# Three first-layer chunks as three rounded matmuls each, and four slot sums in one operation

**Trace summary.** The page is one execution under the profiler, slowest core; times in us unless marked ns, Lnnn a source line. Parts: engine busy times, 40 slices in busy tenths (PEclk is TensorE's granted clock), DMA queues, the critical chain, the costliest instruction groups (busy, mean ns, idle before and its releaser), DMA issues.

```text
span 1761.3 us, 27261 instructions
## 1 busy us (share of the span) xinstructions
PE 1690.2 (96%) x6808; PEld 1278.6 (73%) x6808; DVE 1551.7 (88%) x5159; ACT 1270.4 (72%) x4315; POOL 1393.8 (79%) x1044
## 2 busy tenths in 40 slices
PE   0699999999999999999999999999999999999998
PEld 0376777777777777777777777777777777777773
DVE  0688999999999999999999999999999999999981
ACT  1477777777777777777777777777777777777772
POOL 7399988888888888888888888888888867766770
PEclk9999999999999999999999999999999999999999
DMA  4422221221222222122122212212221221222000
GB/s 112 160 64 64 82 62 61 81 78 46 81 81 62 61 81 80 44 81 81 60 63 81 78 46 81 81 58 65 82 78 45 81 79 54 64 79 75 2 1 1
DMA packets 84369, 119.47 MB, mean 68 GB/s; under 512 B 13201, under 2 KB 34321, under 8 KB 84082
## 3 DMA queue, kind: packets, MB, share of 16 engines
q1 hardware_dynamic: 75586, 112.73, 19.9%
q0 software_dynamic: 8192, 4.21, 1.7%
q10 hardware_dynamic: 432, 0.79, 0.1%
HBM read 109.29 MB, written 8.39 MB: 67 GB/s over the span
## 4 chain that ended last, share of the span: by engine, by line
PE 88%; POOL 8%; issue 2%; DVE 1%; DMA 1%; ACT 0%; ACTq 0%; POOLq 0%; SPq 0%; DVEq 0%
PE ps L516 25%; PE ps L515 25%; PE ps L514 25%; PE ps L504 12%; POOL emb L223 3%; POOL scaled L230 2%; POOL scaled L233 1%; PE ps L508 1%; PE ps L578 1%; POOL fold L238 1%; DVE acc L440 1%; PE ps L572 0%; PE ps L573 0%; DMA x_rep<-x_by_field 0%; ACT scaled L303 0%
## 5 line engine op out<-in xcount | busy, mean ns | idle before, releaser
L303 ACT ACTIVATE scaled<-ps,emb 128x128 f32<-128x128 f32 x4096 | 1171.0, 372 | 393.4 <-PE ps L516 388.1
L440 DVE SCALAR_TENSOR_TENSOR acc<-ps,emb,acc 128x128 f32<-128x128 f32 x3328 | 964.0, 343 | 57.1 <-PE ps L516 42.8
L514 PE MATMUL ps<-w_lo,p_hi 128*128 128x512 f32 x2048 | 904.4, 442 | 7.0 <-DVE acc L440 3.5
L516 PE MATMUL ps<-w_hi,p_lo 128*128 128x512 f32 x2048 | 804.7, 393 | 0.0
L515 PE MATMUL ps<-w_hi,p_hi 128*128 128x512 f32 x2048 | 803.0, 392 | 0.0
L230 POOL TENSOR_TENSOR scaled<-scaled 128x1024 f32<-128x1024 f32 x256 | 614.0, 2399 | 234.0 <-ACT scaled L303 232.8
L514 PEld LDWEIGHTS ps<-w_lo,p_hi 128*128 128x128 f32 x2048 | 385.7, 188 | 152.3 <-issue 61.8
L515 PEld LDWEIGHTS ps<-w_hi,p_hi 128*128 128x128 f32 x2048 | 385.1, 188 | 134.3 <-issue 59.7
L516 PEld LDWEIGHTS ps<-w_hi,p_lo 128*128 128x128 f32 x2048 | 384.6, 188 | 83.5
L233 POOL TENSOR_TENSOR scaled<-scaled 128x512 f32<-128x512 f32 x256 | 333.2, 1302 | 20.1
L504 PE MATMUL ps<-z,w_in 128*128 128x512 f32 x512 | 263.0, 597 | 58.3 <-DVE z L401 58.3
(11 more groups left out here) (42 smaller groups left out, 284.4 us busy)
## 6 DMA issues: line engine op xcount, KB each, us to landing
x_rep<-x_by_field SPq DMA_DIRECT2D x381, 256.0 KB, 3.8
x_by_field<-x_t SPq DMA_DIRECT2D x128, 64.0 KB
emb<-table,ids_sb POOLq DMA_INDIRECT x256, 2.4
scaled<-filt SPq DMA_DIRECT2D x1, 2048.0 KB, 12.1
t_w<-w_top SPq DMA_DIRECT2D x2, 512.0 KB
x_rep<-x_by_field ACTq DMA_DIRECT2D x3, 256.0 KB, 4.8
w_in<-filt SPq DMA_DIRECT2D x1, 384.0 KB, 3.5
w_in<-filt_t SPq DMA_DIRECT2D x1, 384.0 KB, 3.7
```

The source lines that it names most:

```text
L303: one = nc.scalar.activation(scaled[:, g % 3, H_BANK * c + j, :], ps[:, A_AT + n % A_RING, j * N2:(j + 1) * N2], ACT.Copy, scale=field_sca ...
L440: nc.vector.scalar_tensor_tensor(to, ps[:, D_AT + n % D_RING, j * N2:(j + 1) * N2], field_scalar(g, H_BANK * (A_BANKS + c) + j), before, A ...
L514: nc.tensor.matmul(to, p_hi[:, t % 2, cols], w1_lo[:, c, :], start=True, stop=False)
L516: return nc.tensor.matmul(to, p_lo[:, t % 2, cols], w1_hi[:, c, :], start=False, stop=True)
```

**Timings so far.**

| what | value |
|---|---|
| median of three runs | 1762.48 us |
| the profiled execution: its own time / span of the trace | 1763.09 us / 1761.3 us |
| TensorE (PE) busy | 1690.2 us, 96% |
| VectorE (DVE) busy | 1551.7 us, 88% |
| ScalarE (ACT) busy | 1270.4 us, 72% |
| GpSimd (POOL) busy | 1393.8 us, 79% |
| chain that ended last | PE 88%, POOL 8%, issue 2%, DVE 1%, DMA 1% |
| mean granted clock of TensorE | 0.998 of full speed |

**Reference program.**

```python
e = stack([tbl_f[ids[:, f]] for f in range(32)], axis=1)     # (1024, 32, 32)
# two layers; x0 = prev = e at first
z = einsum('bhd,bmd->bhmd', x0, prev).reshape(b, h * m, d)
cur = relu(einsum('bpd,pn->bnd', z, W))                      # 128 outputs
# the sums over d of both layers, beside dense_ctx, go into the perceptron
h = relu(concat([sum_d(cur1), sum_d(cur2), dense_ctx]) @ W_top1 + b_top1)
y = relu(h @ W_top2 + b_top2) @ W_top3
```

**Change tried.** From tile 2 on, the first three chunks of the first layer are split into a rounded high part (ScalarE) and the rest (GpSimd for chunk 0, VectorE for chunks 1 and 2), and each goes through TensorE as three rounded matmuls in place of one float32 matmul; chunk 3 stays float32 and is now first in order. The two chains of a slot end in a PSUM bank and in `even`, and are merged and summed once for four slots; GpSimd folds the four column groups of that sum once per block. The places of the operations within a tile are set anew.

```diff
-L1_AT = {10: 0, 12: 1, 14: 2}
-L1_END = {0: 3, 2: 4}
+L1_AT = {10: 3, 13: 1, 15: 2}
+L1_END = {0: 0, 2: 4}
+L1_ORDER = (3, 1, 2, 0)
-Z1_AT = {0: 0, 2: 1, 8: 2, 10: 3, 12: 4}
-HALF_AT, R_AT, RELU_AT = 14, 15, 3
-TURN_AT = 7
+Z1_AT = {0: 0, 2: 1, 3: 2, 6: 3, 7: 4}
+LOW_AT = {9: 1, 11: 2}
+HI_AT = {4: 0, 6: 1, 7: 2}
+LOW_AFTER = {2: 0}
+HALF_AT, HALF_LOW_AT, R_AT, RELU_AT = 10, 13, 14, 3
+TURN_AT = 12
...
+            def z1_low(t, n):                                  # GpSimd
+                pool.wait_ge(z1_hi_ready, SPLIT * (t - SPLIT_FROM) + n + 1)
+                nc.gpsimd.tensor_tensor(z1_lo[:, n, :], z1[:, n, :], z1_hi[:, n, :].bitcast(F32),
+                                        ALU.subtract).then_inc(z1_lo_pool, 1)
...
+            def fold_sum2(k):                                  # GpSimd, once per block
+                wide = sum2_wide[:, k % 2, :]
+                pool.wait_ge(summed, T_BLOCK * (k + 1))
+                nc.gpsimd.tensor_tensor(wide[:, 0:2 * P], wide[:, 0:2 * P], wide[:, 2 * P:4 * P],
+                                        ALU.add).then_inc(sum2_folded, 1)
+                pool.wait_ge(sum2_folded, 2 * k + 1)
+                nc.gpsimd.tensor_tensor(wide[:, 0:P], wide[:, 0:P], wide[:, P:2 * P],
+                                        ALU.add).then_inc(sum2_folded, 1)
...
+            def z1_high(t, n):                                 # ScalarE
+                act.wait_ge(z1_ready, Z1_OPS * t + n + 1)
+                if t > SPLIT_FROM:
+                    act.wait_ge(l1_chunks, SHIFTS * (t - 1) + L1_ORDER.index(n) + 1)
+                nc.scalar.activation(z1_hi[:, n, :], z1[:, n, :], ACT.Copy).then_inc(z1_hi_ready, 1)
...
+            def z1_low(t, n):                                  # VectorE
+                dve.wait_ge(z1_hi_ready, SPLIT * (t - SPLIT_FROM) + n + 1)
+                nc.vector.tensor_tensor(z1_lo[:, n, :], z1[:, n, :], z1_hi[:, n, :].bitcast(F32),
+                                        ALU.subtract).then_inc(z1_lo_dve, 1)
...
-            def merge(g):
-                dve.wait_ge(mac, MACS * (g + 1))
-                nc.vector.tensor_tensor(chains_end(g), chains_end(g), acc[:, g % 2, 0, :],
+            def merge(t):
+                dve.wait_ge(mac, MACS * D_TILE * (t + 1))
+                nc.vector.tensor_tensor(ps[:, T_BANK, :], ps[:, T_BANK, :], even[:].rearrange("p s n -> p (s n)"),
                                         ALU.add).then_inc(merged, 1)
...
-                    if g and q == 1:
-                        merge(g - 1)
-                    if g and q == 3:
-                        sum2(g - 1)
+                    if t and dd == 0 and q == 1:
+                        merge(t - 1)
+                    if t and dd == 0 and q == 5:
+                        sum2(t - 1)
...
+                if n < SPLIT and t >= SPLIT_FROM:              # TensorE
+                    pe.wait_ge(z1_hi_ready, SPLIT * (t - SPLIT_FROM) + n + 1)
+                    nc.tensor.matmul(ps[:, L1_BANK, :], w0_lo[:, n, :], z1_hi[:, n, :], start=first, stop=False)
+                    nc.tensor.matmul(ps[:, L1_BANK, :], w0_hi[:, n, :], z1_hi[:, n, :], start=False, stop=False)
...
+                    nc.tensor.matmul(ps[:, L1_BANK, :], w0_hi[:, n, :], z1_lo[:, n, :],
+                                     start=False, stop=False).then_inc(l1_chunks, 1)
```

More of the change, by code:

```diff
@@ L39 @@
 TURNS = 4
+SPLIT = 3
+LOW_POOL = 1
+SPLIT_FROM = 2
 Z1_OPS = SHIFTS + 1
@@ L51 @@
 STEPS = D_TILE * A_BANKS
-L1_AT = {10: 0, 12: 1, 14: 2}
-L1_END = {0: 3, 2: 4}
+L1_AT = {10: 3, 13: 1, 15: 2}
+L1_END = {0: 0, 2: 4}
+L1_ORDER = (3, 1, 2, 0)
 P_AT, SUM1_AT = 4, 5
-Z1_AT = {0: 0, 2: 1, 8: 2, 10: 3, 12: 4}
-HALF_AT, R_AT, RELU_AT = 14, 15, 3
-TURN_AT = 7
+Z1_AT = {0: 0, 2: 1, 3: 2, 6: 3, 7: 4}
[4 more added lines that the diff above has]
+TURN_AT = 12
 SUM2_AT = 8
+FOLD2_AFTER = 1
 def build_dlrm(nc, ctx_t, ids, tables, w_top1, b_top1, w_top2, b_top2, w_top3, filt0, filt0_t, mask0, filt1, ident, out):
@@ L79, in build_dlrm @@
         z1 = sb("z1", [P, SHIFTS + 1, COLS], F32)
+        z1_hi = sb("z1_hi", [P, SPLIT, COLS], F32R)
+        z1_lo = sb("z1_lo", [P, SPLIT, COLS], F32R)
+        w0_hi = sb("w0_hi", [P, SPLIT, N1], F32R)
+        w0_lo = sb("w0_lo", [P, SPLIT, N1], F32R)
         half_hl = sb("half_hl", [P, COLS], F32R)
@@ L90, in build_dlrm @@
         acc = sb("acc", [P, 2, 2, N2], F32)
+        even = sb("even", [P, D_TILE, N2], F32)
         sum1_wide = sb("sum1_wide", [P, 2, COLS], F32)
-        sum2_rows = sb("sum2_rows", [P, 2, N2], F32)
+        sum2_wide = sb("sum2_wide", [P, 2, COLS], F32)
         sums = sb("sums", [P, 2, BATCH], F32)
@@ L112, in build_dlrm @@
         s2_ps = ps[:, L1_BANK, 0:P]
-        def chains_end(g):
-            return ps[:, T_BANK, P * (g % 2):P * (g % 2 + 1)]
         ids_in = sem("ids_in")
@@ L131, in build_dlrm @@
         r_ready = sem("r_ready")
+        z1_hi_ready = sem("z1_hi_ready")
+        z1_lo_pool = sem("z1_lo_pool")
+        z1_lo_dve = sem("z1_lo_dve")
         half_hi = sem("half_hi")
@@ L152, in build_dlrm @@
         summed = sem("summed")
+        sum2_folded = sem("sum2_folded")
         s2_turned = sem("s2_turned")
@@ L254, in _ @@
                 fold_products(g)
+                if g % D_TILE in LOW_AFTER and g // D_TILE + 2 < TILES:
+                    z1_low(g // D_TILE + 2, LOW_AFTER[g % D_TILE])
                 if g < BLOCK_SLOTS // 2:
@@ L267, in _ @@
                     fold_sum1(g // BLOCK_SLOTS)
+                if g % BLOCK_SLOTS == FOLD2_AFTER and g > BLOCK_SLOTS:
+                    fold_sum2(g // BLOCK_SLOTS - 1)
+            fold_sum2(BLOCKS - 1)
         @block.scalar
@@ L274, in _ @@
             nc.scalar.activation(w0_lhh[:], w0_in[:, 0, SHIFTS, :], ACT.Copy).then_inc(w0_hi_ready, 1)
+            nc.scalar.activation(w0_hi[:], w0_in[:, 0, 0:SPLIT, :], ACT.Copy).then_inc(w0_hi_ready, 1)
             act.wait_ge(ctx_loaded, 16 * 6)
@@ L334, in _ @@
                         take_sum2(block_of(t) - 1)
+                    if step in HI_AT and t + 2 < TILES:
+                        z1_high(t + 2, HI_AT[step])
                     if step == HALF_AT and t + 2 < TILES:
@@ L363, in _ @@
             nc.vector.tensor_tensor(w0_sum, w0_sum, w0_in[:, 1, :, :], ALU.add).then_inc(w0_ready, 1)
-            dve.wait_ge(w0_hi_ready, 1)
+            dve.wait_ge(w0_hi_ready, 2)
+            nc.vector.tensor_tensor(w0_lo[:], w0_sum[:, 0:SPLIT, :], w0_hi[:].bitcast(F32),
+                                    ALU.subtract).then_inc(w0_lo_ready, 1)
             nc.vector.scalar_tensor_tensor(w0_lhh[0:64, :], w0_lhh[0:64, :].bitcast(F32), mask[0:64, :],
@@ L396, in z1_chunk @@
                 dve.wait_ge(rep_in[t % 2], 16 * REPS * (t // 2 + 1))
-                if t >= 1 and n < SHIFTS:
-                    dve.wait_ge(l1_chunks, SHIFTS * (t - 1) + n + 1)
+                if t > SPLIT_FROM and n < LOW_POOL:
+                    dve.wait_ge(z1_lo_pool, LOW_POOL * (t - SPLIT_FROM - 1) + n + 1)
+                elif t > SPLIT_FROM and n < SPLIT:
+                    dve.wait_ge(z1_lo_dve, (SPLIT - LOW_POOL) * (t - SPLIT_FROM - 1) + n - LOW_POOL + 1)
+                elif t >= 1 and n < SHIFTS:
+                    dve.wait_ge(l1_chunks, SHIFTS * (t - 1) + L1_ORDER.index(n) + 1)
                 elif t >= 1:
@@ L438, in multiply_add @@
                     before = acc[:, g % 2, chain, :]
-                to = chains_end(g) if q == MACS - 1 else acc[:, g % 2, chain, :]
+                to = acc[:, g % 2, chain, :]
+                if q == MACS - 2:
+                    to = even[:, g % D_TILE, :]
+                if q == MACS - 1:
+                    to = ps[:, T_BANK, (g % D_TILE) * P:(g % D_TILE + 1) * P]
                 nc.vector.scalar_tensor_tensor(to, ps[:, D_AT + n % D_RING, j * N2:(j + 1) * N2],
@@ L442, in multiply_add, with sum2 @@
                                                ALU.mult, ALU.add).then_inc(mac, 1)
-            def merge(g):
-                dve.wait_ge(mac, MACS * (g + 1))
-                nc.vector.tensor_tensor(chains_end(g), chains_end(g), acc[:, g % 2, 0, :],
+            def merge(t):
+                dve.wait_ge(mac, MACS * D_TILE * (t + 1))
+                nc.vector.tensor_tensor(ps[:, T_BANK, :], ps[:, T_BANK, :], even[:].rearrange("p s n -> p (s n)"),
                                         ALU.add).then_inc(merged, 1)
[L449 to L453, removed]
+            def sum2(t):
+                k = block_of(t)
+                wide = sum2_wide[:, k % 2, :]
+                dve.wait_ge(merged, t + 1)
+                if t % T_BLOCK == 0:
                     if k >= 2:
                         dve.wait_ge(s2_turned, k - 1)
-                    nc.vector.tensor_scalar(rows, chains_end(g), 0.0, None, ALU.max).then_inc(summed, 1)
+                    nc.vector.tensor_scalar(wide, ps[:, T_BANK, :], 0.0, None, ALU.max).then_inc(summed, 1)
                 else:
-                    dve.wait_ge(summed, g)
```

(36 more changed lines are left out.)

**Outcome.** Slower: a run takes 0.61% more time than it did.

The changed kernel takes 1772.99 us (median of four runs, 1772.35 to 1773.88) against 1762.56 us before (median of four runs): ratio 1.0061, 95% interval 1.0044 to 1.0078. It is slower by about 10 us, where 1732 us was forecast.

What follows compares the result with a forecast made beforehand. TensorE was taken to bound the kernel: 186 converted chunks at 0.18 us save 33 us, added work hides, and the tail adds 2.5 us. 1762.5 - 33 + 2.5 = 1732 us, 8 in 10 between 1726 and 1747.

Steps and rivals of the forecast that it cites:

- tight, not over: VectorE's load per tile: net about 0.5 us added (up to 0.8), against about 1.7 us idle in a 25.7 us tile.
- The ring of three banks: First eight steps of a tile: nine wide operations put VectorE about 1.7 us behind, which the three-bank ring should just absorb.
- the way to a slower kernel: VectorE's bunched operations outrun the ring, TensorE waits 0.7 us per tile, 43 us in all: about 1774 us; slower: 0.08.
- The saving on TensorE: Each converted chunk gives back 0.18 us of TensorE's time; three chunks in each of 62 tiles make 33 us.
- room: GpSimd gains one subtraction a tile and ScalarE three conversions, both said to have room for them.
- The tail: Kernel's end: the last merge, sum and two GpSimd folds lengthen it by about 2.5 us.

**Why the prediction was wrong.**

**The main cause: subtractions with both inputs in SBUF stand still while GpSimd folds.** The forecast priced VectorE's two new subtractions at 0.69 us each, the duration of the one like them in the kernel before, and added them to its busy time. In the changed kernel they had a mean of 0.97 us and the old one 1.55 us. The excess, 120.3 - 124 x 0.68 for the new ones and 99.4 - 64 x 0.69 for the old, is 36 + 55 = 91 us, and VectorE was busy for 396 of 400 us in mid-run. So the step that called VectorE's load "tight, not over" failed, by the price of these operations. When the first input of all three came from PSUM (a bank of other values, so this run gives a time and no usable result), with no operation of VectorE's moved, they took 0.68 to 0.69 us and the kernel 1751.4 us: 21.6 us less, and faster than the 1762.5 us before. These 21.6 us decide the sign of the result. They did not fall on every tile: the usual tile took 25.35 us with the waits and 25.36 us without, but the tiles at a block's start took up to 27.1 us and the last ones 26.2 us with them, and 25.3 to 25.6 us without. The Trainium skill states the mechanism (SBUF — State Buffer, Who interferes with whom): a VectorE instruction with two SBUF inputs contends with a GpSimd instruction that reads SBUF. The trace agrees: a subtraction begun at 1604.36 us ended at 1606.77, 0.54 us behind the fold that ended at 1606.23.

**Why the kernel before did not show it.** There the one subtraction of this kind began in 59 of 64 tiles with no addition of GpSimd's under way, mostly at the end of a gather, and took 0.69 us with both inputs in SBUF. The other five began inside a fold and took 0.79 to 2.46 us, which gave a mean of 0.75 us over the span: the trace before held the sign, but in few tiles. The row that the forecast used, 0.689 us in mid-run, gave a duration without contention, and the forecast took it as the operation's own price at any place. With GpSimd busy for 379 of 400 us in place of 338, fewer such gaps are left. How much is lost depends on phase: with GpSimd's own subtraction left out (105 us less busy), the kernel became slower, 1787.2 us, as its 2.41 us fold now began just ahead of VectorE's second low part in 58 of 62 tiles.

**The ring of three banks that "should just absorb" the first eight steps did not quite.** The forecast had VectorE some 1.7 us behind after nine wide operations, and named a TensorE wait from this as the way to a slower kernel. That wait exists, but it cost 0.2 us per tile, not the 0.7 us that the sentence needed. That the time named for this way, about 1774 us (1775 us by its own terms), lies close to the measured 1773.0 is luck. With the contention gone, moving one of the nine operations a step later took the kernel from 1751.4 to 1740.9 us and a tile from 25.36 to 25.15 us. It explains 10.4 us of the miss, and not the sign. The move was not tried with the inputs left in SBUF, so the split into 21.6 and 10.4 us holds for this order of the two.

**The saving on TensorE was sized rightly.** 3 x (0.87 - 0.69) = 0.54 us per tile were forecast. The usual tile fell from 25.69 to 25.15 us, by 0.54 us, once VectorE no longer held TensorE up; in the changed kernel 0.34 us of it are visible.

**The 62 tiles are not all alike.** The saving was counted for every converted tile. In the first ones GpSimd issues two gathers per slot, and its work, not TensorE's, sets the pace: in the trace before, its folds and gathers and their issue are the chain from 71 to 189 us. The forecast gave GpSimd's new subtraction (1.30 us) "room" in every tile. From the first to the 7th conversion of p_hi the time went from 154.7 to 160.2 us with no contention left in the subtractions from tile 3 on and the wait taken out, where the forecast had about 2.7 us less; the changed kernel took 163.1 us. This term was missing, some 8 us. The new subtraction stands on the chain twice in that stretch of that trace (at 123.6 and 181.9 us), but that it makes all of the 8 us is not shown: with it left out from tile 3 on and the inputs in SBUF, the stretch took 160.9 us, now with VectorE's operations on the chain. The tail, forecast at 2.5 us more, took 0.8 us more in the changed kernel.

The sum: 1773.0 measured, less 21.6 (contention) and 10.4 (bunching), is about 1741; the remaining 9 us over 1732 lie in the first tiles (8 us) and in the time up to the first tile (3 us more in that trace, whose execution was 1.7 us above its median), less about 1 us that the tail was forecast too long. The time up to the first tile varied from 65.1 to 67.6 us among the changed kernels' traces; what sets it was not tried.

**What to carry to other kernels.**

Before VectorE work is added beside a busy GpSimd, ask of each operation whether both its inputs lie in SBUF: the price of such an operation is up to its own time plus what is left of the GpSimd addition that it meets (here it ended 0.5 to 0.7 us behind it), and a duration read where GpSimd was idle says nothing of this. An input in PSUM avoided it here, as did a place in one of GpSimd's pauses; a kernel that really makes these products in PSUM was not tried. And in a profile, a group whose mean has grown although its operation is the same can be a sign of contention: here such waits were booked as busy time, and no list of waits had them.

**What the runs showed of the hardware.**

- The contention goes both ways. After it, GpSimd's 128x512 fold took 1.63 us in place of 1.29; and a gather issued at 1013.02 us, while VectorE's subtraction ran (1012.89 to 1013.56), took 1.38 us in place of 0.96, as all 50 gathers begun during such a subtraction took 1.24 to 1.41 us. With PSUM inputs the gathers' mean fell from 1.04 to 0.96 us.
- VectorE operations with one input in PSUM kept means of 0.68 to 0.69 us for 128x512 in every run; none of them took over 0.70 us.
- Less work on one engine (105 us less on GpSimd) made the kernel 14 us slower, as its long fold now met VectorE's second low part in 58 of 62 tiles.
- A float32 matmul of 128x512 between rounded ones costs more of TensorE's time than three rounded ones: 0.87 against 0.69 us, and three such exchanges took 0.54 us off the usual tile (25.69 to 25.15 us).
